# Making part of the first feed-forward block beside the first row tiles

## The chip, the cores and the metric

The kernel runs on all 8 NeuronCores of one Trainium2 chip. Every core gets its own sequence of 2048 rows and runs the same program on it; nothing is exchanged between cores. The metric is device time in microseconds of the slowest core, the median of three runs.

A core has five engines that run side by side and wait for each other through semaphores: TensorE (PE, with its weight load PEld) for matmuls into the eight banks of PSUM, VectorE (DVE), ScalarE (ACT), GpSimd (POOL) and SyncE (SP, which here only issues DMAs). Each engine works through its own list of instructions in order. DMAs issued by SP, ACT and POOL are moved by 16 DMA engines.

## The reference

For each sequence x of 2048 x 1024:

```python
xn = (x - mean) / sqrt(var + 1e-5)              # over the 1024 features
logp = log_softmax(xn);  p = exp(logp)
neg_ent = sum(p * logp)                         # one number a row i
cross = einsum('bid,bjd->bij', p, logp)
attn = softmax(-(neg_ent[:, :, None] - cross))  # over j
attention = einsum('bij,bjd->bid', attn, xn)
gate, up = xn @ w_gate.T / 127, xn @ w_up.T / 127   # int weights, 3072 hidden
ffn = (silu(gate) * up) @ w_down.T / 127
out = x + attention + ffn
```

A softmax over j does not see neg_ent, so the scores are exp(p_i . xn_j - lse_j), and what is divided out is their sum.

## The kernel before

The 2048 rows are 16 tiles of 128 rows; the 1024 features are 8 chunks of 128 (`dc`).

**The first stage** takes the tiles one by one, in steps k = 0 to 17. Tile k is loaded (SP, `load_x`, three in flight), DVE makes mean and variance (`stats`), ACT 1/std (`rstd`), DVE the shift (`neg_mean_rstd`), POOL writes the normalised tile in bf16 (`xntok`), ACT its exponential and the row sum (`exp_tile`), DVE divides (`p_tok`, to `ptile`). Both the normalised tile and p are needed with features on the partitions. The normalised tile is transposed by a DMA (SP, `xnT`). p of the first eight tiles (`EARLY = 8`) is transposed by TensorE (`transp_p`, 8 matmuls against an identity) and copied out of PSUM by DVE (`evac_pT`); p of later tiles is transposed by a DMA.

Between these steps TensorE makes score units (`score`): unit (j, t0, nt) is the scores of key tile j against nt query tiles from t0, 8 matmuls of 128 x 128 by nt x 128 columns. A table made ahead (`score_units`) says at which step k each unit stands, 41 units (`NEARLY`) in the first stage: 18 of 256 columns and 23 of 512. ACT empties a unit with an exponential (`evac_score`), half of a step's units ahead of `exp_tile` of the next step and half behind it. Four PSUM banks are used in turn for the units (`SCORE_BANK`), and a unit waits until the last unit in its bank is emptied. Dummy matmuls (`warm`) run at the start (24), in step 1 (8) and in step 2 (8).

**Attention** (`attend`, 16 tiles in 4 groups, with the remaining 32 score units between them) follows, with no wait of TensorE that the profile shows. Its banks are 2 to 4 and 5 to 7 in turn.

**Feed-forward**: the 3072 hidden units are 6 blocks of 4 chunks of 128. A block has 8 passes `gate_up` (chunk `hcb`, half `th` of the rows), each 16 gate matmuls and 16 up matmuls of 512 columns, then 16 tiles of `down`. ACT makes silu of gate into `scr`, DVE the product into `ex_hd`. The integer weights are cast to bf16 by POOL's DMAs while they are loaded.

In the program `ps` is PSUM, `scr` a buffer of two tiles in f32 that holds the exponentials, later the silu, and `xntok` the normalised rows.

## Time and profile before

| | us |
|---|---|
| median of three runs | 751.55 (750.17 to 751.66) |
| profiled execution, its own time | 750.76 |
| span of the profiled core (core 1) | 749.1 |
| spans of the eight cores | 746.1 to 749.1 |
| TensorE matmul busy | 738.6 (99%) |
| VectorE busy | 244.1 (33%) |
| ScalarE busy | 124.8 (17%) |
| GpSimd busy | 29.0 (4%) |
| chain that ended last | PE 94%, DMA 3% |

The span runs from the first to the last instruction on the slowest core. "Busy" of PE counts matmuls that are in the pipeline, so that it does not say that they run at their peak, and the dummy matmuls count as well. The chain of waits is followed backwards from the last instruction to whatever released it. A row of a timeline gives the start, the duration, the engine, the line and what is written from what, and in brackets how long the engine stood idle before it and what ended that. A row of a table by stretches gives for each engine its busy time and, in brackets, its instructions, then the clock granted to TensorE as a share of 2.4 GHz, the busy share of the DMA engines and what they moved in GB/s.

### The profile page before, as it was taken

To read this page: it belongs to the slowest core of one execution; us is meant where nothing else is said; L and a number is where in the kernel's file an instruction comes from. 1 tells how busy PE (TensorE), PEld (TensorE's weight loads), DVE (VectorE), ACT (ScalarE), POOL (GpSimd) and SP (SyncE) were. 2 spreads that over 40 slices of the span, in tenths; PEclk is the share of its full clock that TensorE was granted. 3 is DMA by queue.
4 is the path that set the end of the run, shared out by engine and by line. 5 is a ranking of instruction groups with operands and counts; after the bars stand their busy time and mean duration, and the time that the engine had idled before them with its cause. 6 is when DMAs were issued, how large, how long until landed. Compare 5 with 4: busy or idle time off the path is not lost.

```text
span 749.1 us, 9346 instructions; the slowest of 8 cores (746.1 to 749.1 us)
## 1 busy us (share of the span) xinstructions
PE 738.6 (99%) x3764; PEld 366.3 (49%) x3764; DVE 244.1 (33%) x301; ACT 124.8 (17%) x204; POOL 29.0 (4%) x38
## 2 busy tenths in 40 slices
PE   8999999999999999999999999999999999999997
PEld 3654664664666444444444444444444444444443
DVE  6753020020122111551137211641147111731156
ACT  5776104104100111001110111001110111001100
POOL 2321000000000100000000000000000000000000
PEclk9999999999999999999999999999999999999999
DMA  9997000000600670621024300730043300000037
GB/s 239 245 178 129 1 0 1 1 1 0 97 18 1 95 130 1 107 35 28 1 43 70 58 1 0 113 55 3 0 66 48 56 1 1 0 1 1 1 153 296
DMA packets 33306, 42.58 MB, mean 57 GB/s; under 512 B 26352, under 2 KB 26608, under 8 KB 30960
## 3 DMA queue, kind: packets, MB, share of 16 engines
q0 software_dynamic: 2592, 18.88, 15.9%
q1 hardware_dynamic: 30240, 22.45, 12.5%
q8 instruction: 31, 0.51, 0.3%
q10 hardware_dynamic: 432, 0.66, 0.2%
q14 instruction: 11, 0.09, 0.1%
HBM read 46.17 MB, written 8.39 MB: 73 GB/s over the span
## 4 chain that ended last, share of the span: by engine, by line
PE 94%; DMA 3%; SPq 1%; issue 1%; DVE 1%; POOL 0%; DVEq 0%; POOLq 0%
PE ps L390 22%; PE ps L404 22%; PE ps L440 22%; PE ps L341 12%; PE ps L367 5%; PE ps L363 5%; PE ps L365 5%; DMA xnT<-xntok 2%; SPq L268 1%; DMA x_sb<-x 1%; SPq L262 0%; POOL xntok L287 0%; PE ps L326 0%; PE ps L430 0%; DVE st_bn L561 0%
## 5 line engine op out<-in xcount | busy, mean ns | idle before, releaser
L404 PE MATMUL ps<-xnT,pT_gu 128*128 128x512 bf16 x768 | 173.6, 379 | 0.0
L390 PE MATMUL ps<-xnT,pT_gu 128*128 128x512 bf16 x768 | 173.6, 379 | 0.0
L440 PE MATMUL ps<-ex_hd 128*128 128x512 bf16 x760 | 165.0, 379 | 0.0
L640 DVE TENSOR_TENSOR ex_hd<-scr,ps 128x1024 bf16<-128x1024 f32 x48 | 58.6, 1221 | 279.9 <-ACT scr L542 279.9
L646 DVE SCALAR_TENSOR_TENSOR x_sb<-ps,x_sb 128x1024 f32<-128x1024 f32 x95 | 115.7, 1224 | 41.4 <-PE ps L440 41.4
L404 PEld LDWEIGHTS ps<-xnT,pT_gu 128*128 128x128 bf16 x768 | 75.1, 98 | 90.6
L390 PEld LDWEIGHTS ps<-xnT,pT_gu 128*128 128x128 bf16 x768 | 75.2, 98 | 90.5
L440 PEld LDWEIGHTS ps<-ex_hd 128*128 128x128 bf16 x760 | 74.4, 98 | 89.7
L542 ACT ACTIVATE scr<-ps 128x1024 f32<-128x1024 f32 x48 | 49.2, 1024 | 413.4 <-PE ps L404 413.4
L341 PE MATMUL ps<-pT_gu,xnT 128*128 128x512 bf16 (+1 forms) x584 | 114.0, 357 | 1.9 <-DMA xnT<-xntok 1.9
L341 PEld LDWEIGHTS ps<-pT_gu,xnT 128*128 128x128 bf16 x584 | 57.5, 99 | 55.9 <-issue 2.8
L367 PE MATMUL ps<-xntok,ex_hd 128*128 128x341 bf16 x256 | 78.9, 308 | 0.0
L363 PE MATMUL ps<-xntok,ex_hd 128*128 128x342 bf16 x256 | 78.9, 308 | 0.0
L365 PE MATMUL ps<-xntok,ex_hd 128*128 128x342 bf16 x256 | 78.9, 308 | 0.0
L509 ACT ACTIVATE ex_hd<-ps,st_nls 128x512 bf16<-128x512 f32 (+1 forms) x73 | 45.2, 632 | 98.9 <-PE ps L341 98.7
L597 DVE RECIPROCAL recd<-ps 128x1 f32<-128x1 f32 x16 | 2.7, 168 | 156.7 <-PE ps L367 156.7
L365 PEld LDWEIGHTS ps<-xntok,ex_hd 128*128 128x128 bf16 x256 | 24.9, 97 | 12.9
L363 PEld LDWEIGHTS ps<-xntok,ex_hd 128*128 128x128 bf16 x256 | 24.9, 97 | 12.9
L367 PEld LDWEIGHTS ps<-xntok,ex_hd 128*128 128x128 bf16 x256 | 24.9, 97 | 12.7
L491 ACT ACTIVATE scr<-x_sb,st_nmr,st_rstd 128x1024 f32<-128x1024 f32 x16 | 19.8, 1239 | 11.9 <-DVE st_nmr L569 11.9
L287 POOL TENSOR_SCALAR xntok<-x_sb,st_rstd,st_nmr 128x1024 bf16<-128x1024 f32 x16 | 19.1, 1195 | 44.5 <-DVE st_nmr L569 44.5
L299 POOL DMA_DIRECT2D pT_gu<-wg x6 | 3.3, 557 | 344.8 <-PE ps L404 217.3
(32 smaller groups left out, 125.4 us busy)
## 6 DMA issues: line engine op xcount, KB each, us to landing
o<-x_sb SPq DMA_DIRECT2D x15, 512.0 KB, 2.8
x_sb<-x SPq DMA_DIRECT2D x14, 512.0 KB, 5.9
pT_gu<-wg POOLq DMA_DIRECT2D x6, 1024.0 KB, 10.2
pT_gu<-wu POOLq DMA_DIRECT2D x6, 1024.0 KB, 16.4
ex_hd<-wd POOLq DMA_DIRECT2D x6, 1024.0 KB, 10.1
x_sb<-x ACTq DMA_DIRECT2D x2, 256.0 KB, 4.6
x_sb<-x SPq DMA_DIRECT2D x2, 256.0 KB, 4.5
xnT<-xntok SPq DMA_TRANSPOSE x16, 4.7
```

The costliest lines, as they stand in the source:

```text
L341: ins = te.matmul(bank(SCORE_BANK[n], nt * 128), xnT_sl(dc, j * 128, 128), pT_sl(dc, t0 * 128, nt * 128), start=(dc == 0), stop=(dc == NDC ...
L363: te.matmul(bank(bk, C3), lhsT, xtok_sl(j, 0, C3), start=st_, stop=sp_)
L365: te.matmul(bank(bk + 1, C3), lhsT, xtok_sl(j, C3, C3), start=st_, stop=sp_)
L367: ins = te.matmul(bank(bk + 2, C3 - 1), lhsT, xtok_sl(j, 2 * C3, C3 - 1), start=st_, stop=sp_)
L390: te.matmul(gate[:, q * 512:(q + 1) * 512], wg_sl(b, dc, hcb), xnT_sl(dc, th * 1024 + q * 512, 512), start=(dc == 0), stop=(dc == NDC - 1))
L404: ins = te.matmul(up[:, q * 512:(q + 1) * 512], wu_sl(b, dc, hcb), xnT_sl(dc, th * 1024 + q * 512, 512), start=(dc == 0), stop=(dc == NDC ...
L440: ins = te.matmul(out[:, q * 512:(q + 1) * 512], hact_sl(hcb, tt * 128, 128), wd_sl(b, hcb, q * 512, 512), start=(hcb == 0), stop=(hcb == ...
L491: a.activation(e32_sl(t), xs(t), AF.Exp, bias=st_nmr[:, t:t + 1], scale=st_rstd[:, t:t + 1], accum_out=st_s[:, t:t + 1]).then_inc(s_exp, 1)
L509: a.activation(ex_sl(sg, j, t0 % 4 * 128, nt * 128), bank(SCORE_BANK[n], nt * 128), AF.Exp, bias=st_nls[:, j:j + 1]).then_inc(s_m1e, 1)
L542: a.activation(e32_sl(idx), unit2((2 * idx) % 4), AF.Silu, scale=S127).then_inc(s_silu, 1)
L640: v.tensor_tensor(out=hact_sl(hcb, th * 1024, 1024), in0=e32_sl(idx), in1=unit2((2 * idx + 1) % 4), op=ALU.mult).then_inc(s_hact, 1)
L646: v.scalar_tensor_tensor(out=xs(tt), in0=unit2(tt % 4), scalar=S127SQ, in1=xs(tt), op0=ALU.mult, op1=ALU.add).then_inc(s_acc, 1)
```

## The change

Gate and up of the first two weight chunks (`AHEAD = 2`, chunks 0 and 1 of block 0) are made for the first 512 rows (`TA = XEARLY * 128`) in the first stage, in eight blocks (tile t, chunk c) of 16 matmuls of 128 columns. They stay in PSUM: gate and up of chunk 0 in banks 2 and 3, of chunk 1 in banks 6 and 7, one quarter of a bank for each tile. Behind the last tile they are copied into `scr` (gate by ACT, up by DVE). ACT makes silu of gate after its last score unit, and DVE the products behind its twelfth attention tile. The first passes of chunks 0 and 1 in block 0 then make only the second 512 columns (`qs = (1,)`).

The weights for this come by two DMAs of POOL with a cast (1 MB read and 512 KB written each, `wa`), into the place of the last two x tiles; x tile 14 is loaded once the last of the blocks is done (`s_ahd`). The normalised tiles 0 to 3 are transposed by TensorE (`transp_xn`) and copied out by ACT (`evac_xnT`), and not by DMAs. Banks 2, 3, 6 and 7 are taken, so score units have banks 0 and 1 up to step 5, and 0, 1 and 5 afterwards; p is transposed through bank 4 alone. The table of score units has none in step 6, and four in steps 7 and 8 (before 1, 5 and 2). The dummy matmuls are 18 at the start and none later. The identity is loaded by ACT's queue ahead of the second half of x tile 1.

```diff
+XEARLY = 4
+AHEAD = 2
+AHEAD_BANK = [(2, 3), (6, 7)]
+TA = XEARLY * 128
+AHEAD_AT = {1: ([], [(0, 0)]), 2: ([(1, 0)], [(0, 1)]),
+            3: ([(1, 1)], [(2, 0), (2, 1)]), 4: ([(3, 0)], [(3, 1)])}
-WARM = {-1: 24, 1: 8, 2: 8}
+WARM = 18
...
-SCORE_BANK = [(0, 1, 6, 7)[n % 4] if n < NEARLY else n % 2
+NTHIRD = sum(len(UNITS_AT[k]) for k in range(XEARLY + 2))
+XN_BANK, P_BANK = 5, 4
+SCORE_BANK = [n % 2 if n < NTHIRD or n >= NEARLY else (XN_BANK, 0, 1)[n % 3]
               for n in range(len(UNITS))]
...
@@ sync
+                if t == NT - AHEAD:
+                    sy.wait_ge(s_ahd, 1)
                 sy.dma_start(out=xs(t), in_=x_r[:, t, :]).then_inc(s_x[t], 16)
...
-                if k < NT:
+                if XEARLY <= k < NT:
                     sy.wait_ge(s_xnc, k + 1)
                     sy.dma_start(
                         out=dc_view(xnT[:, :], k), in_=xtok_sl(k, 0, D),
...
@@ gpsimd
+            def load_ahead(c):
+                o = c * 2 * D
+                g.dma_start(out=wa_sl(c, 0, 0, 2 * D),
+                            in_=wa_hbm[:, o:o + 2 * D]).then_inc(s_wa[c], 16)
+            g.wait_ge(s_xh[0][0], 16)
+            g.wait_ge(s_xh[0][1], 16)
+            load_ahead(0)
             for t in range(NT):
+                if t == 1:
+                    load_ahead(1)
                 g.wait_ge(s_nmr, t + 1)
...
@@ tensor
+            def transp_xn(t):
+                te.wait_ge(s_xnc, t + 1)
+                if t >= 1:
+                    te.wait_ge(s_xnTe, t)
+                for dc in range(NDC):
+                    o = XN_BANK * 1024 + dc * 128
+                    ins = te.transpose(ps_bf[:, o:o + 128],
+                                       xtok_sl(t, dc * 128, 128), sb_id[:, :])
+                ins.then_inc(s_xnTr, 1)
+            def ahead(t, c):
+                if c == 0:
+                    te.wait_ge(s_xnTe, t + 1)
+                if t == 0:
+                    te.wait_ge(s_wa[c], 16)
+                for gu in range(2):
+                    out = bank(AHEAD_BANK[c][gu])[:, t * 128:(t + 1) * 128]
+                    for dc in range(NDC):
+                        ins = te.matmul(out, wa_sl(c, gu, dc * 128, 128),
+                                        xnT_sl(dc, t * 128, 128),
+                                        start=(dc == 0), stop=(dc == NDC - 1))
+                if (t, c) == (XEARLY - 1, AHEAD - 1):
+                    ins.then_inc(s_ahd, 1)
...
@@ tensor, attend
+                if ii < AHEAD:
+                    te.wait_ge(s_gta, ii + 1)
+                    te.wait_ge(s_upa, ii + 1)
...
@@ tensor, gate_up
+                qs = (1,) if b == 0 and hcb < AHEAD and th == 0 else (0, 1)
                 for dc in range(NDC):
-                    for q in range(2):
+                    for q in qs:
...
@@ scalar
+            def evac_xnT(t):
+                a.wait_ge(s_xnTr, t + 1)
+                a.activation(dc_view(xnT[:, :], t), tr_view(XN_BANK * 1024),
+                             AF.Copy).then_inc(s_xnTe, 1)
...
                     rstd(k)
+                if 1 <= k <= XEARLY:
+                    evac_xnT(k - 1)
...
+                if k == NT + 1:
+                    a.wait_ge(s_ahd, 1)
+                    for c in range(AHEAD):
+                        a.wait_ge(s_pc, NT - 1 + c)
+                        a.activation(gate_a(c), bank(AHEAD_BANK[c][0]),
+                                     AF.Copy).then_inc(s_gta, 1)
...
@@ vector
+            v.wait_ge(s_ahd, 1)
+            for c in range(AHEAD):
+                v.wait_ge(s_pc, NT - 1 + c)
+                v.tensor_copy(out=up_a(c), in_=bank(AHEAD_BANK[c][1])).then_inc(
+                    s_upa, 1)
+            for ii in range(12):
+                attend_evac(ii)
+            for c in range(AHEAD):
+                v.wait_ge(s_att, 12)
+                v.wait_ge(s_sila, c + 1)
+                v.wait_ge(s_upa, c + 1)
+                v.tensor_tensor(out=hact_sl(c, 0, TA), in0=gate_a(c),
+                                in1=up_a(c), op=ALU.mult).then_inc(s_ha, 1)
```

TensorE's list at the start of the program, before. L317 are dummy matmuls, L326 the transposes of p, L341 score units (8 matmuls each):

```order
L317 MATMUL ps<-ex_hd 128x512 x24
L326 MATMUL ps<-sb_id,ptile 128x128 x8
L317 MATMUL ps<-ex_hd 128x512 x8
L326 MATMUL ps<-sb_id,ptile 128x128 x8
L317 MATMUL ps<-ex_hd 128x512 x8
L341 MATMUL ps<-pT_gu,xnT 128x256 x8
L326 MATMUL ps<-sb_id,ptile 128x128 x8
L341 MATMUL ps<-pT_gu,xnT 128x256 x8
```

The same stretch now, a few rows further. L528 are dummy matmuls, L377 transposes of the normalised tile, L367 of p, L390 blocks of gate and up (16 matmuls each), L412 score units:

```order
L528 MATMUL ps<-ex_hd 128x512 x18
L377 MATMUL ps<-sb_id,xntok 128x128 x8
L367 MATMUL ps<-sb_id,ptile 128x128 x8
L377 MATMUL ps<-sb_id,xntok 128x128 x8
L390 MATMUL ps<-xnT,x_sb 128x128 x16
L367 MATMUL ps<-sb_id,ptile 128x128 x8
L390 MATMUL ps<-xnT,x_sb 128x128 x16
L377 MATMUL ps<-sb_id,xntok 128x128 x8
L390 MATMUL ps<-xnT,x_sb 128x128 x16
L412 MATMUL ps<-pT_gu,xnT 128x256 x8
```

Three blocks and three transposes of the normalised tile now stand ahead of the first score unit. The third block of these is the first one that uses the second weight chunk.

ScalarE's list in steps 3 and 4 now. L567 and L570 are `rstd`, L585 is `evac_xnT`, L578 `exp_tile`, L590 `neg_lse`, L601 `evac_score`:

```order
L567 ACTIVATE st_lnv<-st_mv,st_eps 128x1 [waits meanvar]
L570 ACTIVATE st_rstd<-st_lnv 128x1 [waits lnvar]
L585 ACTIVATE xnT<-ps 128x8x128 [waits xn_tr]
L578 ACTIVATE scr,st_s<-x_sb,st_nmr,st_rstd 128x1024 [waits neg_mean_rstd,p_tok]
L590 ACTIVATE st_nls<-st_rs 128x1 [waits recip_sum]
L567 ACTIVATE st_lnv<-st_mv,st_eps 128x1 [waits meanvar]
L570 ACTIVATE st_rstd<-st_lnv 128x1 [waits lnvar]
L585 ACTIVATE xnT<-ps 128x8x128 [waits xn_tr]
L601 ACTIVATE ex_hd<-ps,st_nls 128x256 [waits score,neg_lse]
L578 ACTIVATE scr,st_s<-x_sb,st_nmr,st_rstd 128x1024 [waits neg_mean_rstd,p_tok]
```

L585 is new; the exponential of a tile now stands behind the copy of the transposed tile before it.

## Rows read from the trace of the kernel before

**Rows 1.** Spans and mean granted clock of three cores.

```profile
core 0: 748.3 us, clock 0.997
core 1: 749.1 us, clock 0.997
core 3: 746.6 us, clock 1.000
```

**Rows 2.** Timeline of TensorE on core 1, first 60 us.

```profile
1.95 8.18 PE L317 MATMUL ps<-ex_hd 128*128 128x512 bf16 x24 [1.95 <-DVE ex_hd L617]
...
10.60 1.89 PE L317 MATMUL ps<-ex_hd 128*128 128x512 bf16 x8
...
19.59 0.61 PE L326 MATMUL ps<-sb_id,ptile 128*128 128x128 bf16 x8 [1.69 <-DVE ptile L583]
20.78 4.45 PE L341 MATMUL ps<-pT_gu,xnT 128*128 128x256 bf16 x24 [0.59 <-DMA xnT<-xntok]
...
36.83 0.61 PE L326 MATMUL ps<-sb_id,ptile 128*128 128x128 bf16 x8
37.27 20.09 PE L341 MATMUL ps<-pT_gu,xnT 128*128 128x256 bf16 x120
58.63 3.61 PE L341 MATMUL ps<-pT_gu,xnT 128*128 128x512 bf16 x16 [1.26 <-DMA xnT<-xntok]
```

**Rows 3.** A stretch of core 1: busy times, TensorE's granted clock, DMA.

```profile
21.30:24.60 3.30, 3.30 (x18) 2.38 (x17) 2.46 (x7) 2.62 (x9) 1.20 (x1) 0.51 1.06 255
```

**Rows 4.** Timelines, first matmul of attention on cores 1, 0 and 3.

```profile
79.34 0.31 PE L363 MATMUL ps<-xntok,ex_hd 128*128 128x342 bf16 x1
...
78.31 0.31 PE L363 MATMUL ps<-xntok,ex_hd 128*128 128x342 bf16 x1
...
76.41 0.31 PE L363 MATMUL ps<-xntok,ex_hd 128*128 128x342 bf16 x1
```

**Rows 5.** Chain of waits on core 1: two passes of gate and up.

```profile
247.56 3.45 PE ps L390 x16
251.01 3.45 PE ps L404 x16
```

**Rows 6.** Groups by line and shape on core 1, 0 to 80 us.

```profile
L491 ACT ACTIVATE scr<-x_sb,st_nmr,st_rstd 128x1024 f32<-128x1024 f32 x16 | 19.8, 1239 | 11.9 <-DVE st_nmr L569 11.9
L509 ACT ACTIVATE ex_hd<-ps,st_nls 128x512 bf16<-128x512 f32 x23 | 15.6, 683 | 8.5 <-PE ps L341 8.3
L583 DVE TENSOR_SCALAR ptile<-scr,st_rs 128x1024 bf16<-128x1024 f32 x16 | 12.0, 753 | 8.9 <-DMA pT_gu<-ptile 7.1 <-DVE st_rs L576 1.6
L509 ACT ACTIVATE ex_hd<-ps,st_nls 128x256 bf16<-128x256 f32 x18 | 7.9, 468 | 0.7 <-PE ps L341 0.7
L590 DVE COPY pT_gu<-ps 128x1024 bf16<-128x1024 bf16 x8 | 5.4, 676 | 3.6 <-PE ps L326 3.6
```

**Rows 7.** Groups of the whole program: silu of a whole pass.

```profile
L542 ACT ACTIVATE scr<-ps 128x1024 f32<-128x1024 f32 x48 | 49.2, 1024 | 413.4 <-PE ps L404 413.4
```

**Rows 8.** Timeline of ScalarE on core 1: two exponentials of tiles.

```profile
13.21 1.24 ACT L491 ACTIVATE scr<-x_sb,st_nmr,st_rstd 128x1024 f32<-128x1024 f32 x1 [1.04 <-DVE st_nmr L569]
...
16.37 1.24 ACT L491 ACTIVATE scr<-x_sb,st_nmr,st_rstd 128x1024 f32<-128x1024 f32 x1 [1.12 <-DVE st_nmr L569]
```

**Rows 9.** Core 0: the third and fourth loads; a stretch of it.

```profile
6.85 2.40 SPq L253 DMA_DIRECT2D x_sb<-x  x2
...
14.00:16.00 2.00, 2.00 (x12) 1.12 (x11) 1.89 (x5) 0.95 (x2) 0.86 (x1) 0.50 1.09 304
```

**Rows 10.** Core 1: issue of a weight load, the stretch behind it, its landing.

```profile
191.78 0.69 POOL L299 DMA_DIRECT2D pT_gu<-wg  x1 [127.44 <-PE ps L341]
...
192.00:194.00 2.00, 2.00 (x16) 1.33 (x14) 0.00 (x0) 0.00 (x1) 1.01 (x2) 1.00 0.00 0
...
pT_gu<-wg POOLq DMA_DIRECT2D x1, 1024.0 KB, 10.1
pT_gu<-wu POOLq DMA_DIRECT2D x1, 1024.0 KB, 16.3
```

**Rows 11.** Core 1: a stretch with x loads alone.

```profile
6.00:7.00 1.00, 1.00 (x3) 0.30 (x2) 0.18 (x2) 0.50 (x2) 0.00 (x0) 1.00 1.14 404
```

More of the change, by code:

```diff
@@ L146, in build_nc @@
         s_pTd = [sem("pT_in%d" % t) for t in range(NT)]
+        s_wa = [sem("ahead_in%d" % c) for c in range(AHEAD)]
         s_gu = [sem("gu_in%d" % b) for b in range(2)]
@@ L159, in build_nc @@
         s_ate = sem("att_ev")
+        s_upa = sem("up_ahead_ev")
+        s_ha = sem("h_ahead")
         s_hact = sem("hact")
@@ L313, in _ @@
         def _(te):
-            def warm(n):
-                for _i in range(n):
-                    te.matmul(bank(7), ex_sl(1, NT - 1, 0, 128),
-                              ex_sl(1, NT - 1, 0, 512), start=True, stop=True)
             def transp_p(t):
                 te.wait_ge(s_pc, t + 1)
-                if t >= 2:
-                    te.wait_ge(s_pTe, t - 1)
+                if t >= 1:
+                    te.wait_ge(s_pTe, t)
                 for dc in range(NDC):
-                    o = tr_p_bank(t) + dc * 128
+                    o = P_BANK * 1024 + dc * 128
                     ins = te.transpose(ps_bf[:, o:o + 128],
@@ L402, in gate_up @@
                 for dc in range(NDC):
-                    for q in range(2):
+                    for q in qs:
                         ins = te.matmul(up[:, q * 512:(q + 1) * 512],
@@ L447, in _ @@
             te.wait_ge(s_const, 3)
-            warm(WARM[-1])
+            for _i in range(WARM):
+                te.matmul(bank(7), ex_sl(1, NT - 1, 0, 128),
+                          ex_sl(1, NT - 1, 0, 512), start=True, stop=True)
             te.wait_ge(s_id, 16)
@@ L458, in _ @@
                     transp_p(k - 1)
+                front, behind = AHEAD_AT.get(k, ([], []))
+                for t, c in front:
+                    ahead(t, c)
+                if k < XEARLY:
+                    transp_xn(k)
+                for t, c in behind:
+                    ahead(t, c)
                 for _u in range(units - before):
@@ L461, in _ @@
                     n += 1
-                warm(WARM.get(k, 0))
             for sg in range(NSG):
@@ L511, in evac_score @@
                              bias=st_nls[:, j:j + 1]).then_inc(s_m1e, 1)
-            for t in range(2):
-                a.dma_start(out=xs(t)[:, 512:1024],
-                            in_=x_r[:, t, 512:1024]).then_inc(s_xh[t][1], 16)
+            a.dma_start(out=xs(0)[:, 512:1024],
+                        in_=x_r[:, 0, 512:1024]).then_inc(s_xh[0][1], 16)
+            a.dma_start(out=sb_id[:, :], in_=id_hbm[:, :]).then_inc(s_id, 16)
+            a.dma_start(out=xs(1)[:, 512:1024],
+                        in_=x_r[:, 1, 512:1024]).then_inc(s_xh[1][1], 16)
             a.wait_ge(s_const, 1)
@@ L639, in _ @@
                     v.wait_ge(s_m3, idx + 1)
+                    o = TA if b == 0 and hcb < AHEAD and th == 0 else 0
                     v.tensor_tensor(
-                        out=hact_sl(hcb, th * 1024, 1024), in0=e32_sl(idx),
-                        in1=unit2((2 * idx + 1) % 4),
+                        out=hact_sl(hcb, th * 1024 + o, D - o),
+                        in0=e32_sl(idx)[:, o:D],
+                        in1=unit2((2 * idx + 1) % 4)[:, o:D],
                         op=ALU.mult).then_inc(s_hact, 1)
```

50 lines of the change are left out of this document (41 added, 9 removed).

## The prediction

> **What bounds the kernel now.** I read the spans of the cores first, then the chain of waits, then the timeline of TensorE in the first 80 us, because the change adds work there and takes it out at 247 us.
>
> From the first attention matmul on, TensorE never waits. Core 1 starts attention at 79.34 us, core 0 at 78.31, core 3 at 76.41 [rows 4], and their spans are 749.1, 748.3 and 746.6 [rows 1]: the difference is 669.8, 670.0 and 670.2. So the span is the end of the first stage plus a tail of 670 us made of matmuls alone. The time after the change is (a) where attention starts on the worst core and (b) how much shorter the tail is.
>
> In the first stage the reader is to see two halves. Until 20.78 us TensorE has gaps: dummies from 1.95 to 10.1, eight more at 10.60 (two such groups, 1.89 each), idle 1.69 before 19.59 and 0.59 before 20.78 [rows 2]. From 20.78 on it is full. Check: 41 units stand in the stage. A 512-column unit takes 1.73 (two of them are a row of 3.45 for 16 matmuls [rows 5]); the 120 matmuls of 20.09 us are 8 such units and 7 of 256 columns, so a narrow one takes (20.09 - 13.8) / 7 = 0.90 [rows 2]. Whole stage: 23 x 1.73 + 18 x 0.90 = 56.0. From 20.78, 39 units (54.2) and four transposes of p (37.27 - 36.83 = 0.45 each, 1.8) remain, so 56.0, ending at 76.8. Attention really starts at 79.34. Of the 2.5 between, 1.26 is the wait for a transposed tile at 58.63 [rows 2] and 1.65 is half of the 3.3 us in which the granted clock was 0.51, that is the 1.2 GHz level [rows 3]; the rest is rounding. Whatever is put ahead of the point from which TensorE is full is free only as far as the gaps reach; beyond that it costs its full length.
>
> **The change part by part.**
>
> Removed from the tail: 2 chunks x 2 (gate, up) x 8 = 32 matmuls of 512 columns. 16 take 3.45 [rows 5], so 6.9 us, all on the path. Those passes become half as long, 3.45 us, and ACT needs under its 1.02 [rows 7] for a shorter silu; nothing new is late there. The silu and the products of the first 512 rows lie in the attention stage, where both engines are mostly idle: nothing.
>
> Added to the first stage: 8 blocks of 16 matmuls of 128 columns. A block is not in the trace; the nearest row is a transposition, 8 such matmuls in 0.45, so 0.9 a block and 7.2 in all. Below, a 128-column matmul cannot beat a quarter of a 512-column one (0.216 / 4), 6.9 in all; above, at the lower clock, twice that. Four transpositions of the normalised tile: 1.8. Together 9.0 us of TensorE work against 6.9 removed. So the change gains only what falls into gaps, and the gaps must carry more than 2.1 us.
>
> How much do the gaps carry? Follow the worst kind of core. On core 0 the first tile lands late: SP issues the fourth tile's load, which waits for it, only at 6.85 [rows 9]. POOL's first weight load waits for that same tile. Such a load starts to move 2.2 us after its issue at the earliest (issued at 191.78, nothing moved until 194 [rows 10]); I take 2.5, so 9.4. A full weight tensor lands 10.1 after its issue, and the one behind it 16.3 after an issue 0.7 later [rows 10], so a tensor takes 6.9 of transfer and 0.7 for the rest (2.5 + 6.9 + 0.7 = 10.1). The two new loads are half a tensor each, 6.9 together. They share the DMA engines with the x tiles, which alone move at 404 GB/s [rows 11], 1.3 us a tile. Bounds for the landing of the second chunk: 9.4 + 6.9 + 0.7 = 17.0 if x gives way, 9.4 + 13.8 + 0.7 = 23.9 if x takes half of the time all along. Between them I take two x tiles (2.6 us) moved in that stretch, which is what the pipeline uses up at its 3.16 us a tile [rows 8]: 19.6.
>
> That second chunk is what block (0, 1) waits for, and behind it on TensorE's list stand all score units. Ahead of it are 2 blocks, 2 transpositions of p and 3 of xn (about 4.1 us of work): these fall into gaps, partly at 1.2 GHz, as core 0 shows 0.50 from 14 to 16 us already with its dummies [rows 9]. The half clock costs nothing while the chunk is being waited for.
>
> From 19.6 on TensorE is full. Left are 6 blocks (5.4), one transposition of xn (0.45), six of p (2.7) and 56.0 of units: 64.6. The stage would end at 84.2 without stalls.
>
> Stalls: units now have two banks up to step 5, then three, where there were four. ACT works in order. I walked steps 3 to 9 with the durations of [rows 6] (exponential 1.24, emptying 0.47 and 0.68, p 0.75, copy of p 0.68). The third unit of step 5 needs the bank of the first one of that step, which ACT empties only behind the exponential of tile 5, and that stands behind the unit of step 4 on ACT's list: 0.8. The first unit of step 7 needs the bank of the 512-column unit just before it (step 6 has none to stand between): 1.0. A full bank is met again in steps 8 and 9: 0.7 and 0.6. Sum 3.1; from below 0, if ACT is ahead of my walk, from above 5. That is 87.3. The wait of 1.26 goes, since TensorE is later than the DMA transposes then. Step 10 onwards is unchanged, with ACT as close to full as before.
>
> Costed at nothing: the copy of xn by ACT, about 1.02 like the PSUM read of [rows 7], fits in the 1.04 to 1.12 us that ACT idles before each tile's exponential [rows 8]; uncovered, it delays a tile by 0.8 once. Four DMA transposes fewer, x loads not tied to them, the identity ahead of half a tile on ACT's queue (0.4 on tile 1): all beside the wait for the weights. The wait of x tile 14 for the last block: the block stands in step 4, the load in step 9. The copies of gate and up at the end (ACT 0.7 each, DVE alike) run while 10 us of units are still queued.
>
> Sum: 87.3 against 79.34 is +8.0; tail -6.9; net +1.1. The profiled execution took 750.76, which gives 751.9; the median of the runs shown lies 0.8 above it, so 752.7 as a median.
>
> A rule that speaks on the bounds: the Trainium skill, "DMA: Bandwidth & Descriptors", section "Queues, rings and completion order", says that each DMA engine goes round the queues that have work, a whole packet at a time. With eight rows to a packet on both sides, and rows of 0.43 us of an engine for the weights (3.45 x 16 / 128) against 0.16 for x, the weights would get 0.73 of the time; this estimate of mine puts the second chunk at 19.6 as well, and by the rule the end at 23.9 would fall away, and rival 2 with it. No row before shows x and weight loads side by side.
>
> **The rivals.**
>
> 1. *Weights early, few stalls* (faster). If x gives way, the second chunk lands at 17.0, but tile 2's transposition is not done before 17.5 on core 0 (1.2 GHz, first tile late), so the stage resumes at 17.5; with half of the stalls it ends at 17.5 + 64.6 + 1.5 = 83.6, net 4.3 - 6.9 = -2.6: 749.0. For it: every stall of my walk hangs on a few tenths. Against: the walk has ACT over 90% busy in steps 6 to 9. With no stalls at all, 747.4; that is the floor of this mechanism.
>
> 2. *Weights late* (slower). The mechanism is one wait, block (0, 1) for the second chunk, with x taking half of the DMA time: 23.9 + 64.6 + 2 = 90.5, net +4.3: 755.9. Each microsecond of landing later is one of time, and the change breaks even at a landing of 18.5. For it: x loads 5 to 8 are no longer held by transposes and are issued as fast as tiles land. Against: the longer rows of the weights.
>
> 3. *All of it hides* (faster). The stage ends no later than now, and 6.9 come back: 744.7. Against: TensorE has 9.0 us more to do, between 10.1 and 20.78 the rows show 3.8 of dummies and 2.3 of idle time, and it is full behind them; it needs a hidden reserve that the rows don't show.
>
> **How the numbers follow.** Likeliest case (0 to +3 around +1.1, own range 751.5 to 754.5): 0.40. Rival 1: 0.32. Rival 2: 0.20. Rival 3: 0.08. A measurement of this kernel tells 0.2%, 1.5 us, from no change. Faster by more: 0.22 of rival 1 and all of rival 3, 0.30. Within: 0.18 of the likeliest and 0.10 of rival 1, 0.28. Slower: 0.22 of the likeliest and rival 2, 0.42. The range 748.0 to 756.2 leaves out rival 3, the end of rival 1 and the late end of rival 2, together under 0.2.
>
> **What the profile would show.** Right: TensorE idle before the first block of the second chunk, ended by its DMA, at 19 to 20 us on cores like core 0; attention starting at 86 to 89 us; the first passes of gate and up at 1.73 for 8 matmuls; short idles of TensorE before score units in steps 5 to 9 ended by ACT. Wrong: attention starting before 84 (the stalls or the wait for the weights are not there) or after 90 (weights late); waits of DVE or ACT for x tiles 3 to 6, which I have at nothing; the half clock lasting behind 20 us, which would add half of its length.

## The result and the profile after

The changed kernel takes 753.57 us in the median (753.28 to 753.95), the kernel before 751.66 beside it; the ratio is 1.0031, with a 95% interval of 1.0018 to 1.0044. By the ratio it is slower by 2.3 us (1.4 to 3.3 by the interval), and 1.1 were predicted. The ratio is taken over the executions in which no half of the chip ran at a lower clock, so it is not the quotient of the two medians. The loss may be nearer to the upper end: in three later jobs, with 17 to 26 executions each, the kernel before took 750.16 to 750.36, and against those the same 753.57 would be 3.2 to 3.4 slower. The profiled execution took 753.93 us; its slowest core was core 2 with a span of 752.4.

The page of the changed kernel (core 2): the span, the busy times, the groups of gate and up, and the two weight loads.

```profile
span 752.4 us, 9608 instructions; the slowest of 8 cores (749.9 to 752.4 us)
PE 737.0 (98%) x3870; PEld 371.6 (49%) x3870; DVE 246.3 (33%) x305; ACT 129.2 (17%) x212; POOL 30.1 (4%) x40
L481 PE MATMUL ps<-xnT,pT_gu 128*128 128x512 bf16 x752 | 170.1, 379 | 0.0
L467 PE MATMUL ps<-xnT,pT_gu 128*128 128x512 bf16 x752 | 170.1, 379 | 0.0
x_sb<-wa POOLq DMA_DIRECT2D x2, 512.0 KB, 10.1
```

Gate and up have 16 matmuls each less than before (752 for 768). Attention begins on the eight cores at 87.66, 88.03, 87.95, 87.12, 87.56, 87.44, 88.56 and 88.19 us, a mean of 87.8. Before it began at 78.31, 79.34, 77.65, 76.41, 78.38, 76.11, 77.86 and 76.01, a mean of 77.5 (three of them are [rows 4]). So the first stage ends 10.3 us later in the mean, and the latest core 9.2 later than the latest before.

TensorE's last row ends the tail (core 1 before, then core 2 of the changed kernel):

```profile
742.95 1.90 PE L430 MATMUL ps<-ex_hd 128*128 128x512 bf16 x12
...
744.65 1.90 PE L509 MATMUL ps<-ex_hd 128*128 128x512 bf16 x12
```

From the start of attention to the end of that row it is 665.5 us before and 658.6 now, the same on all eight cores to 0.01 us: the tail gives back 6.9. From there to the end of the span the last stores take 4.2 to 4.8 us before and 4.2 to 5.8 in this execution.

The timeline of TensorE on core 2 of the changed kernel, from the dummies to attention, answers to [rows 2]:

```profile
1.95 6.57 PE L528 MATMUL ps<-ex_hd 128*128 128x512 bf16 x18 [1.95 <-DVE ex_hd L729]
...
13.37 0.61 PE L367 MATMUL ps<-sb_id,ptile 128*128 128x128 bf16 x8 [2.96 <-DVE ptile L695]
14.91 1.01 PE L377 MATMUL ps<-sb_id,xntok 128*128 128x128 bf16 x8 [0.94 <-POOL xntok L334]
16.28 1.87 PE L390 MATMUL ps<-xnT,x_sb 128*128 128x128 bf16 x16 [0.35 <-DMA x_sb<-wa]
...
18.79 1.91 PE L390 MATMUL ps<-xnT,x_sb 128*128 128x128 bf16 x16
...
21.07 1.06 PE L390 MATMUL ps<-xnT,x_sb 128*128 128x128 bf16 x16
...
24.62 1.95 PE L390 MATMUL ps<-xnT,x_sb 128*128 128x128 bf16 x32
...
33.53 2.76 PE L412 MATMUL ps<-pT_gu,xnT 128*128 128x256 bf16 x16 [0.73 <-ACT ex_hd L601]
...
37.33 2.76 PE L412 MATMUL ps<-pT_gu,xnT 128*128 128x512 bf16 x16 [0.59 <-ACT ex_hd L601]
...
41.57 3.94 PE L412 MATMUL ps<-pT_gu,xnT 128*128 128x256 bf16 x24 [0.17 <-ACT ex_hd L601]
...
49.91 38.21 PE L412 MATMUL ps<-pT_gu,xnT 128*128 128x256 bf16 x200 [0.47 <-ACT ex_hd L601]
87.95 0.31 PE L438 MATMUL ps<-xntok,ex_hd 128*128 128x342 bf16 x1
```

L377 transposes xn, L367 p, L390 are the blocks, L412 score units. Three things are to be seen. The row at 21.07 is block (0, 1), the first of the second chunk, with no wait in front of it on this core. The blocks at 16.28 and 18.79 take 1.87 and 1.91 us, the later ones 1.95 for two: the first ones ran at the lower clock. And from 33 us on four waits for ScalarE stand ahead of score units, 2.0 us in all. From block (0, 1) to attention it is 66.9 us.

On core 6, the latest one, the weights are in the chain:

```profile
16.18 1.86 PE L390 MATMUL ps<-xnT,x_sb 128*128 128x128 bf16 x16 [1.19 <-DMA x_sb<-wa]
...
21.70 1.05 PE L390 MATMUL ps<-xnT,x_sb 128*128 128x128 bf16 x16 [1.01 <-DMA x_sb<-wa]
...
88.56 0.31 PE L438 MATMUL ps<-xntok,ex_hd 128*128 128x342 bf16 x1
```

Again 66.9 us. Three cores (1, 6, 7) wait for the second chunk at block (0, 1), which starts at 20.25 to 21.70 on the eight, in the mean at 20.9. Six cores wait for the first chunk, 0.2 to 1.2 us.

By stretches on core 2 (columns as in [rows 3]), the clock and the DMA engines:

```profile
10.00:20.00 10.00, 5.75 (x60) 5.22 (x58) 6.88 (x17) 5.83 (x14) 2.57 (x3) 0.70 1.02 218
...
17.00:20.00 3.00, 3.00 (x31) 3.00 (x30) 1.60 (x5) 1.74 (x6) 0.80 (x1) 0.50 1.04 273
...
22.00:26.00 4.00, 4.00 (x68) 3.91 (x66) 2.54 (x8) 3.17 (x8) 0.75 (x2) 1.00 0.99 260
```

Between 17 and 20 us TensorE is full and at 0.50, the 1.2 GHz level; the idle time before that was 2.96 and 0.94 us. From 22 us on it is at 1.00. The DMA engines are full all through.

Why p of tile 0 came only at 13.37 stands in VectorE's timeline (core 2):

```profile
11.29 0.69 DVE L673 BATCH_NORM_STATS2 st_bn<-x_sb 128x6 f32<-128x512 f32 x1 [2.38 <-DMA x_sb<-x]
...
12.47 0.75 DVE L695 TENSOR_SCALAR ptile<-scr,st_rs 128x1024 bf16<-128x1024 f32 x1
```

The second half of x tile 1, behind the identity on ScalarE's queue, landed at 11.3, and the division that makes p of tile 0 stands behind it on VectorE's list.

### The profile page after: what moved, and what is told of

Its sections match the earlier page's. It is cut to its first block, busy times and chain, and to the rows that moved or that the text cites. A ratio compares the mean times of both kernels' runs of the same rounds, so it can differ in the third digit from the quotient of the medians.

```text
span 752.4 us, 9608 instructions; the slowest of 8 cores (749.9 to 752.4 us)
## 1 busy us (share of the span) xinstructions
PE 737.0 (98%) x3870; PEld 371.6 (49%) x3870; DVE 246.3 (33%) x305; ACT 129.2 (17%) x212; POOL 30.1 (4%) x40
## 3 DMA queue, kind: packets, MB, share of 16 engines
q0 software_dynamic: 2880, 19.92, 16.9%
## 4 chain that ended last, share of the span: by engine, by line
PE 95%; DMA 2%; issue 1%; ACT 0%; DVE 0%; DVEq 0%; ACTq 0%; POOLq 0%
PE ps L519 22%; PE ps L467 22%; PE ps L481 22%; PE ps L412 14%; PE ps L440 5%; PE ps L442 5%; PE ps L438 5%; DMA x_sb<-wa 1%; PE ps L390 1%; DMA x_sb<-x 1%; PE ps L367 0%; PE ps L509 0%; ACT ex_hd L601 0%; PE ps L377 0%; ACT scr L578 0%
## 5 line engine op out<-in xcount | busy, mean ns | idle before, releaser
L481 PE MATMUL ps<-xnT,pT_gu 128*128 128x512 bf16 x752 | 170.1, 379 | 0.0
L467 PE MATMUL ps<-xnT,pT_gu 128*128 128x512 bf16 x752 | 170.1, 379 | 0.0
L768 DVE TENSOR_TENSOR ex_hd<-scr,ps 128x1024 bf16<-128x1024 f32 (+1 forms) x48 | 57.6, 1199 | 274.0 <-ACT scr L654 274.0
L654 ACT ACTIVATE scr<-ps 128x1024 f32<-128x1024 f32 (+1 forms) x48 | 48.3, 1005 | 468.8 <-PE ps L481 468.8
L481 PEld LDWEIGHTS ps<-xnT,pT_gu 128*128 128x128 bf16 x752 | 73.6, 98 | 88.7
L467 PEld LDWEIGHTS ps<-xnT,pT_gu 128*128 128x128 bf16 x752 | 73.6, 98 | 88.6
L412 PE MATMUL ps<-pT_gu,xnT 128*128 128x512 bf16 (+1 forms) x584 | 112.7, 353 | 2.1 <-ACT ex_hd L601 2.0
L412 PEld LDWEIGHTS ps<-pT_gu,xnT 128*128 128x128 bf16 x584 | 56.5, 98 | 55.9 <-issue 3.6
L601 ACT ACTIVATE ex_hd<-ps,st_nls 128x512 bf16<-128x512 f32 (+1 forms) x73 | 45.1, 631 | 103.1 <-PE ps L412 103.0
L442 PEld LDWEIGHTS ps<-xntok,ex_hd 128*128 128x128 bf16 x256 | 24.9, 97 | 12.7
L578 ACT ACTIVATE scr<-x_sb,st_nmr,st_rstd 128x1024 f32<-128x1024 f32 x16 | 19.7, 1234 | 5.1 <-DVE st_nmr L681 5.1
```

The source lines that it names most:

```text
L412: ins = te.matmul(bank(SCORE_BANK[n], nt * 128), xnT_sl(dc, j * 128, 128), pT_sl(dc, t0 * 128, nt * 128), start=(dc == 0), stop=(dc == NDC ...
L442: ins = te.matmul(bank(bk + 2, C3 - 1), lhsT, xtok_sl(j, 2 * C3, C3 - 1), start=st_, stop=sp_)
L467: te.matmul(gate[:, q * 512:(q + 1) * 512], wg_sl(b, dc, hcb), xnT_sl(dc, th * 1024 + q * 512, 512), start=(dc == 0), stop=(dc == NDC - 1))
L481: ins = te.matmul(up[:, q * 512:(q + 1) * 512], wu_sl(b, dc, hcb), xnT_sl(dc, th * 1024 + q * 512, 512), start=(dc == 0), stop=(dc == NDC ...
L578: a.activation(e32_sl(t), xs(t), AF.Exp, bias=st_nmr[:, t:t + 1], scale=st_rstd[:, t:t + 1], accum_out=st_s[:, t:t + 1]).then_inc(s_exp, 1)
L601: a.activation(ex_sl(sg, j, t0 % 4 * 128, nt * 128), bank(SCORE_BANK[n], nt * 128), AF.Exp, bias=st_nls[:, j:j + 1]).then_inc(s_m1e, 1)
```

## The experiments

Eleven kernels, each timed in five rounds against the kernel before. Attention start is the mean of the eight cores in the profiled execution; the last column is that mean less 77.5, plus the tail of TensorE (-6.9 with two chunks, -3.45 with one, 0 without), and is the difference that these two alone would give.

| kernel | median, us | before beside it | ratio, 95% interval | attention start | start and tail |
|---|---|---|---|---|---|
| the change | 753.57 | 751.66 | 1.0031 (1.0018 to 1.0044) | 87.8 | +3.4 |
| e1_x1_first | 754.35 | 750.36 | 1.0053 (1.0041 to 1.0065) | 88.8 | +4.4 |
| e2_dummies | 753.72 | 750.36 | 1.0042 (1.0029 to 1.0055) | 87.5 | +3.0 |
| e3_no_loads | 751.77 | 750.36 | 1.0019 (1.0010 to 1.0028) | 85.6 | +1.2 |
| e4_banks_only | 753.94 | 750.36 | 1.0045 (1.0033 to 1.0057) | 80.9 | +3.4 |
| e5_one_chunk | 750.30 | 750.16 | 1.0004 (0.9995 to 1.0013) | 81.2 | +0.2 |
| e8_one_chunk_3banks | 753.39 | 750.16 | 1.0040 (1.0027 to 1.0053) | 84.5 | +3.5 |
| e6_third_bank | 752.26 | 750.16 | 1.0027 (1.0017 to 1.0038) | 86.3 | +1.8 |
| e7_later_chunk | 750.85 | 750.16 | 1.0008 (0.9998 to 1.0017) | 84.9 | +0.5 |
| e9_two_all | 750.31 | 750.32 | 1.0001 (0.9992 to 1.0010) | 84.5 | +0.1 |
| e10_one_all | 748.99 | 750.32 | 0.9982 (0.9973 to 0.9991) | 79.9 | -1.0 |
| e11_one_x2 | 749.25 | 750.32 | 0.9992 (0.9983 to 1.0001) | 79.2 | -1.8 |

The tail with one chunk is 662.05 us on the cores of e5 and e10, 3.45 less than before. For ten of the twelve kernels the last column is within 0.5 us of the difference that the ratio gives: the end of the first stage and the tail explain the times. It is 1.1 too high for the change, whose kernel before was measured slower than in the later jobs, and says 1.2 too much gain for e11, whose profiled execution (748.36) was its fastest.

### The start: the late tile, the clock, the loads

**e1_x1_first** puts x tile 1 ahead of the identity again.

```diff
-            a.dma_start(out=sb_id[:, :], in_=id_hbm[:, :]).then_inc(s_id, 16)
             a.dma_start(out=xs(1)[:, 512:1024], ...)
+            a.dma_start(out=sb_id[:, :], in_=id_hbm[:, :]).then_inc(s_id, 16)
```

> The changed kernel with one swap on ScalarE's queue: the second half of x tile 1 is loaded ahead of the identity, as the order was before. Theory A (the start is late because the second half of tile 1 lands at 11.2 us and holds VectorE, and with it p of tile 0 until 13.4): the first transposition of p comes 1 to 2 us earlier, but the first weight chunk (16.3 on core 2) and the second (21.1 to 21.7 on cores 1, 6 and 7) stay where they are, so attention starts at 87 to 88 as now (mean of cores 87.8) and the time stays within 0.7 us of 753.6. Theory B (the tiles' chain sets the start, the weights do not): attention starts 1 to 2 us earlier, time 752. If the identity lands later than the first normalised tile, the first transposition waits for it and A and B both lose a little.

Slower by 4.0 us. Core 2:

```profile
10.62 0.61 PE L377 MATMUL ps<-sb_id,xntok 128*128 128x128 bf16 x8 [3.23 <-DMA sb_id<-ident]
...
17.20 1.87 PE L390 MATMUL ps<-xnT,x_sb 128*128 128x128 bf16 x16 [3.41 <-DMA x_sb<-wa]
...
22.09 1.06 PE L390 MATMUL ps<-xnT,x_sb 128*128 128x128 bf16 x16
```

The wait for p of tile 0 is gone, it comes two microseconds earlier (transposed at 11.23), and nothing is won. Attention starts 1.0 us later in the mean. The wait turns into one for the identity and one of 3.41 us for the first weight chunk. The late half of tile 1 was not what held the stage; the weights were next, and on this core 0.9 later than in the change. Why they are later was not tried.

**e2_dummies** keeps TensorE busy: 20 dummies at the start, 12 ahead of p of tile 0, 4 behind it, 3 behind the transposition of tile 1.

> The changed kernel with dummy matmuls put back in TensorE's idle time: 20 at the start, 12 and 4 around the first transposition of p, 3 behind the second one of xn. Theory A (half clock): between 15 and 21 us the granted clock is at the 1.2 GHz level (0.66 to 0.72 on the mean of 10 to 20 us) and two blocks take 1.7 to 1.9 instead of 0.95 each; with the dummies it is at 1.00, TensorE reaches the third block 2 to 3 us earlier where the second weight chunk has landed by then, and attention starts 1 to 2 us earlier on most cores, time about 752. Theory B (the weight loads bound the slowest cores): cores like 6 and 7, which wait 0.95 to 1.0 us for the second chunk even now, gain nothing, and the time of the slowest core stays at 753.2 to 753.6.

On core 2 the granted clock is 1.00 throughout, the rows of the first blocks read 1.05 and 1.06 where they read 1.87 and 1.91, and the time is that of the change (ratios 1.0042 and 1.0031, with intervals that overlap; attention 0.4 earlier). Core 2 tells where it went:

```profile
17.09 1.06 PE L390 MATMUL ps<-xnT,x_sb 128*128 128x128 bf16 x16
...
20.78 1.05 PE L390 MATMUL ps<-xnT,x_sb 128*128 128x128 bf16 x16 [2.18 <-DMA x_sb<-wa]
```

All eight cores now wait for the second chunk, 1.2 to 3.0 us, and block (0, 1) starts at 19.4 to 21.5, mean 20.4. That is 0.5 us earlier than in the change, so the lower clock had been hidden in that wait almost whole. The test is not quite clean, since the longer wait can itself bring the lower clock. On core 6, the slowest of this execution, it did:

```profile
21.00 1.55 PE L390 MATMUL ps<-xnT,x_sb 128*128 128x128 bf16 x16 [2.51 <-DMA x_sb<-wa]
22.34 1.92 PE L412 MATMUL ps<-pT_gu,xnT 128*128 128x256 bf16 x8
```

The granted clock was 0.56 there from 21 to 24 us, and from block (0, 1) to attention it is 68.5 us, where the other seven cores and the change have 66.9: 1.6 us on the core that sets the time.

**e3_no_loads** fills the place of the two chunks with a constant by GpSimd in place of the loads; gate and up of the first two chunks for 512 rows are then of a constant and not of the weights.

> The changed kernel without its two weight loads: GpSimd fills their place with a constant at the start, so gate and up of the first two chunks for the first 512 rows are computed from that constant, and everything else is as in the changed kernel. What the loads cost by their landing and by what they take from the x tiles goes. Theory A (loads matter): x tile 1 lands as before, p of tile 0 is there at 10 to 12 us, no wait for weights, and attention starts 2.5 to 4 us earlier than 87.8 on the mean, 84 to 85; time 750 to 751. Theory B (TensorE's work and the bank stalls set it, the loads hide): attention at 87, time 753. My prediction's own arithmetic with a resume at 17.5 gives 17.5 + 64.6 + 3 = 85.1.

Attention starts 2.2 us earlier than in the change, and the kernel is still 1.4 us slower than before. Theory A had 750 to 751 and attention at 84 to 85, theory B 753 and 87; it lies between them. By the ratios the loads cost 0.9 us of 2.3, by the attention starts 2.2 of 3.4; in neither reading all of the loss. Without them what is left is the late first half, the clock and the waits for ScalarE (0.73, 0.58, 0.17, 0.15 and 0.47 on core 2), as in the change.

### The banks

**e4_banks_only** is the kernel before with the banks of the change and nothing else of it.

```diff
-SCORE_BANK = [(0, 1, 6, 7)[n % 4] if n < NEARLY else n % 2
+NTHIRD = 7
+SCORE_BANK = [n % 2 if n < NTHIRD or n >= NEARLY else (5, 0, 1)[n % 3]
...
-            return (4 + t % 2) * 1024
+            return 4 * 1024
```

> The kernel before with only its banks as in the change: score units in two banks for the first seven, then three (5, 0, 1), and p transposed through bank 4 alone; nothing else changed. Theory A (bank stalls cost what I walked): in the changed kernel TensorE waits for ScalarE before score units 5 to 6 times between 32 and 50 us, 2.8 us in all (gaps of 0.9, 0.75, 0.3, 0.25 and 0.6 on core 2). Here, in another order of units, 1.5 to 3.5 us: attention starts at 79 to 81 on the mean instead of 77.5, time 753 to 755. Theory B (the stalls only appear because the change made ScalarE late): attention at 77.5 to 78.2, time 751.5 to 752.2.

3.6 us slower. Its waits on core 2:

```profile
22.27 1.91 PE L342 MATMUL ps<-pT_gu,xnT 128*128 128x256 bf16 x16 [0.65 <-DVE pT_gu L591]
...
25.83 2.76 PE L342 MATMUL ps<-pT_gu,xnT 128*128 128x256 bf16 x15 [1.21 <-ACT ex_hd L510]
29.58 3.63 PE L342 MATMUL ps<-pT_gu,xnT 128*128 128x512 bf16 x24 [0.54 <-ACT ex_hd L510]
...
42.68 17.50 PE L342 MATMUL ps<-pT_gu,xnT 128*128 128x256 bf16 x97 [0.47 <-ACT ex_hd L510]
```

The wait of 0.65 for VectorE is 0.54 on the same core of the kernel before; the others are new. Taking the banks from the score units, with no work added and none removed, costs as much as the whole change does.

**e5_one_chunk** makes one chunk ahead (`AHEAD = 1`), whose gate and up need two banks, so the units keep four; **e8_one_chunk_3banks** is the same with the banks of the change.

```diff
-AHEAD = 2
+AHEAD = 1
...
-SCORE_BANK = [n % 2 if n < NTHIRD or n >= NEARLY else (XN_BANK, 0, 1)[n % 3]
+SCORE_BANK = [(0, 1, 6, 7)[n % 4] if n < NEARLY else n % 2      # e5 alone
```

> The changed kernel with one weight chunk made ahead instead of two: half of the added blocks (3.6 us), half of what the tail gives back (3.45), one weight load of 1 MB, and banks 6 and 7 free again, so score units have four banks (0, 1, 6, 7). From the third block to the start of attention the changed kernel takes 66.9 us on every core and in every variant, against 64.6 of pure work, so 2.3 us and a little more are stalls. Theory A (work is zero-sum, bank stalls and the weight wait are the loss): attention starts at 87.8 - 3.6 - 2.7 - 0.5 = 81.0 on the mean, tail 666.5, time 0.5 us below or equal to the kernel before. Theory B (the loss lies in the start, transposing xn on TensorE and late tiles, which stays): attention at 83 or later, time 1.5 us above the kernel before.

> As the one-chunk kernel, but with the banks of the change (two for the first seven units, then three). Against its twin it isolates the banks. Theory A (bank stalls): attention starts 2 to 3 us later than in the twin, with idles of TensorE that ScalarE ends before score units in steps 5 to 9. Theory B (with 3.6 us less on TensorE ScalarE is not late and the stalls vanish): within 0.5 us of the twin.

One chunk with four banks is even with the kernel before; with the banks of the change it is slower than that by 3.1 us (753.39 less 750.30, in one job), 2.7 by the two ratios, 3.3 by the attention start. Core 2 of e5, then of e8:

```profile
23.85 1.06 PE L387 MATMUL ps<-xnT,x_sb 128*128 128x128 bf16 x16
...
80.72 0.31 PE L435 MATMUL ps<-xntok,ex_hd 128*128 128x342 bf16 x1
```

```profile
25.47 1.05 PE L387 MATMUL ps<-xnT,x_sb 128*128 128x128 bf16 x16
...
30.95 2.76 PE L409 MATMUL ps<-pT_gu,xnT 128*128 128x256 bf16 x16 [1.07 <-ACT ex_hd L598]
...
34.70 2.76 PE L409 MATMUL ps<-pT_gu,xnT 128*128 128x512 bf16 x16 [0.54 <-ACT ex_hd L598]
...
85.32 0.31 PE L435 MATMUL ps<-xntok,ex_hd 128*128 128x342 bf16 x1
```

No wait for a bank stands ahead of the first of these rows, the last block. From there to attention e5 takes 56.9 us and e8 59.7 in the mean of the cores, so the banks account for 2.8 of the 3.3, and 0.5 was there before. With or without the new work the banks cost about 3 us (2.7 to 3.6). The waits of e8 on core 2 for ScalarE are 1.07, 0.54, 0.21 and 0.47, 2.3 us; e5 has one, of 0.34. Part of what is missing to 2.8 is that a wait costs more from start to start than its bracket shows: in the change a transposition of 0.45 starts at 32.19 and the next unit at 33.53, 0.89 us where the bracket has 0.73.

**e6_third_bank** gives the units bank 5 one step earlier, right behind its last transposition of xn.

```diff
-NTHIRD = sum(len(UNITS_AT[k]) for k in range(XEARLY + 2))
+NTHIRD = sum(len(UNITS_AT[k]) for k in range(XEARLY + 1))
```

> The changed kernel with the third score bank (5) in use from step 5 on instead of step 7; the last copy of a transposed xn has left it by then. Theory A: the two longest idles of TensorE (0.73 before the third unit of step 5, 0.59 before the first unit of step 7) go, and the stretch from the third block to attention shrinks from 66.9 to 65.5 or so; time 1.0 to 1.5 us below the changed kernel, ratio to the kernel before about 1.0015. Theory B (ScalarE as a whole is too slow there, a bank only moves the wait): 66.5 or more, ratio about 1.003.

752.26: 2.1 us over the kernel before, attention 1.6 earlier than in the change. The ratio, 1.0027, is not told apart from 1.0031; only the profile shows the gain. On core 2 the waits of 0.73 and 0.59 are gone, and a new one stands in step 7:

```profile
39.49 3.63 PE L412 MATMUL ps<-pT_gu,xnT 128*128 128x256 bf16 x24 [1.21 <-ACT ex_hd L601]
```

Step 6 has no units, so ScalarE has none to empty around the exponential in step 7, while TensorE makes three units in that time, and the fourth wants the bank of the first. From block (0, 1) to attention it is 66.0 us against 66.9: only 0.9 of the 1.6 us are the bank, and the rest is an earlier block (0, 1) in this execution.

### Other places for the same work

**e7_later_chunk** is e6 with the dummies of e2, and with block (0, 1) one step later, behind a score unit and p of tile 2, so that the second chunk has more time.

```diff
-AHEAD_AT = {1: ([], [(0, 0)]), 2: ([(1, 0)], [(0, 1)]),
-            3: ([(1, 1)], [(2, 0), (2, 1)]), 4: ([(3, 0)], [(3, 1)])}
+AHEAD_AT = {1: ([], [(0, 0)]), 2: ([(1, 0)], []),
+            3: ([(0, 1)], [(2, 0), (1, 1)]), 4: ([(3, 0)], [(2, 1), (3, 1)])}
```

> The changed kernel with the third bank from step 5, the dummy matmuls put back as in the earlier run, and the first block of the second weight chunk moved from step 2 to behind the first score unit of step 3, the others of that chunk behind it, so that the second load has some 1.5 to 2 us more to land and the clock is full when the work comes. Theory A (each of the three causes costs what it showed: late second load up to 2.2 us beside a full clock, banks 1.3): attention starts at 87.8 - 1.3 - 1.5 = 85 on the mean and at 86 to 87 on the slowest core; ratio to the kernel before 0.9995 to 1.001. Theory B (something else, such as the tiles' chain through ScalarE, takes the place of the wait): the same attention start as with the third bank alone.

750.85, which can't be told from the kernel before. The wait for the second chunk is 0.3 to 0.8 us or none, where e2 has 1.2 to 3.0.

**e9_two_all** moves the first blocks of both chunks back once more, and has the units of step 6 where the kernel before has them. **e10_one_all** is the same with one chunk and four banks. **e11_one_x2** is e10 with x tile 2 issued once the first half of tile 0 has landed.

```diff
+AHEAD_AT = {2: ([], [(0, 0), (1, 0)]),
+            3: ([(0, 1)], [(2, 0), (1, 1)]), 4: ([(3, 0)], [(2, 1), (3, 1)])}   # e9
+AHEAD_AT = {2: ([], [(0, 0), (1, 0)]), 3: ([], [(2, 0)]), 4: ([(3, 0)], [])}    # e10, e11
...
-max(k - 1 if k <= XEARLY + 1 else k - 2, 0)
+max(k - 1 if k <= 6 else k - 2, 0)
...
+            sy.wait_ge(s_xh[0][0], 16)                                          # e11 alone
             load_x(2)
```

> Two chunks ahead, with everything that the runs so far point to: third bank from step 5, dummies for the clock, the first blocks of both weight chunks behind the work that does not need them, and the old table of score units for step 6 (unit (4, 0) there, so that ScalarE has units to empty in step 7, where the last run showed one wait of 1.21 us). Theory A (these are the causes and they add): the wait of 1.21 and most of 0.47 go, attention starts at 84.9 - 1.4 = 83.5 on the mean, tail 663, ratio to the kernel before 0.998 to 1.000. Theory B (TensorE is no longer the bound in steps 3 to 8, VectorE and ScalarE are, and each wait taken away comes back behind another): 84.5 or later, ratio 1.0005 or more.

> One chunk ahead with four banks, the dummies, its first block behind work that does not need the weights, and the old table for step 6. The one-chunk kernel started attention at 81.1 on the mean with a tail 3.5 shorter than before, ratio 1.0004. Theory A (the half clock and the empty step cost it 0.7 and 0.3): 80.0 on the mean, ratio 0.9985 to 0.9995. Theory B (the tiles' chain, late by x tile 1, sets it): unchanged at 81, ratio 1.000.

> As the last one, and x tile 2 is issued only once the first half of tile 0 has landed, so that tiles 0 and 1 have the DMA engines first. In the changed kernel the second half of tile 1 lands at 11.2 us, VectorE waits 2.4 us for it, and p of tile 0 reaches TensorE at 13.4 instead of 10.2 to 12.1 before. Theory A (tile 1's lateness holds the chain of tiles): first transposition of p at 11 to 12, attention 1 us earlier than in the last kernel, ratio 0.997 to 0.9985. Theory B (tile 2 then comes later by as much, or the weights do): no change or 0.5 us later.

e9 is even with the kernel before, 750.31. Attention starts at 84.5, as theory B had it, and the ratio of 1.0001 lies between the two theories. e10 takes 748.99 against 750.32, ratio 0.9982 (0.9973 to 0.9991): 1.3 us faster than the kernel before, and 3.7 than the change by the two ratios (0.9982 against 1.0031). e11 is not told apart from either: holding back tile 2 brings nothing in the time, although attention starts 0.7 us earlier than in e10 in the profiled executions. Core 2, the rows of e9 first, then e10:

```profile
17.25 1.95 PE L390 MATMUL ps<-xnT,x_sb 128*128 128x128 bf16 x32
...
46.77 13.61 PE L412 MATMUL ps<-pT_gu,xnT 128*128 128x256 bf16 x81 [0.47 <-ACT ex_hd L610]
...
84.70 0.31 PE L438 MATMUL ps<-xntok,ex_hd 128*128 128x342 bf16 x1
```

```profile
17.47 1.95 PE L387 MATMUL ps<-xnT,x_sb 128*128 128x128 bf16 x32
...
79.60 0.31 PE L435 MATMUL ps<-xntok,ex_hd 128*128 128x342 bf16 x1
```

No weight load is waited for in either, on any core. TensorE waits 0.5 us for ScalarE in e9, in one place (0.8 in two on core 2), and not at all in e10. Two chunks start attention 4.6 us later than one, and the tail gives 3.45 of it back: the second chunk is four blocks at 0.89, 3.6 us on an engine already full, and these waits. The first chunk of e10 costs 2.4 us of start for 3.4 of tail, because its work lies partly in the gaps in which the kernel before had dummies. Which of the moves in e7 to e10 (dummies, place of the blocks, step 6) brought how much was not taken apart: e10 and e5 differ in all three, and by 1.3 us.

## Why the prediction came out as it did

The direction and the likeliest case held (751.5 to 754.5, measured 753.57), by a sum in which one term was too small, one too large and a comparison a little kind. That the net error is only 1 to 2 us is partly luck, as the errors of items 4 and 6 have opposite signs.

1. **Span as start plus tail.** Held; see the last column of the table.
2. **Tail -6.9.** Measured 6.9 on every core. The first passes stand in the chain as forecast, 1.73 us for 8 matmuls:

```profile
256.16 1.73 PE ps L467 x8
257.89 1.73 PE ps L481 x8
```

3. **8 blocks at 0.9, four transpositions at 0.45.** Held from 22 us on: 32 matmuls from 24.62 to the next unit at 26.41, 0.89 a block.
4. **Landing of the second chunk at 19.6: this step failed.** On the one kernel where every core waits for it (e2) it lands at 19.4 to 21.5, on core 6 of the change at 21.7. GpSimd issued the first load there at 6.91, much as taken (6.85), so it is 14.8 us from the first issue to the second landing, where the sum had 2.5 + 6.9 + 0.7 + 2.6 = 12.7. The term "x tiles moved in that stretch" was 2.6 us and is 4.7. Two things are in it and were not told apart: x takes more of the DMA engines, and the second load is issued 3.2 us behind the first, since it stands behind the normalising of tile 0 (first and second issue, core 2):

```profile
6.40 0.66 POOL L323 DMA_DIRECT2D x_sb<-wa  x1 [5.70 <-DMA x_sb<-x]
8.47 1.18 POOL L334 TENSOR_SCALAR xntok<-x_sb,st_rstd,st_nmr 128x1024 bf16<-128x1024 f32 x1 [1.41 <-DVE st_nmr L681]
9.61 0.58 POOL L323 DMA_DIRECT2D x_sb<-wa  x1
```

   The sum treated the two as back to back, which the diff did not allow. The rows speak for the first cause: on core 6 the first chunk landed at 16.18, 9.3 us after its issue, where the sum's own terms without x give 2.5 + 3.45 + 0.7 = 6.65, so the whole 2.6 for x was used up before the second load's place on the list could matter. That load was issued at 10.13, 6 us ahead of the first one's landing.

5. **"The half clock costs nothing while the chunk is being waited for."** Nearly held (block (0, 1) starts 0.5 us earlier in e2, attention 0.4), but the profile is not the one forecast: on five of eight cores no wait for the second chunk is left to see, since the slower blocks and the late p of tile 0 use it up. A reader who looks for that wait alone would have called the step wrong; only e2 shows it. As soon as the weights are given time, the clock should count, which is why e7 to e11 keep the dummies; no run took them out again.
6. **Stalls of 3.1 at four places.** Places right in the main (steps 5, 7, between 7 and 8, and 9), sizes 0.73, 0.59, 0.17 and 0.47, so 2.0 for 3.1; what is left from block (0, 1) to attention is 66.9, not 67.7. The reason given was wrong: the walk had ScalarE over 90% busy in steps 6 to 9, and from 34 to 49 us it was busy 10.21 of 15 us, 68%. The wait of 0.59 before 37.33, followed on core 2 from its start:

```profile
32.19 0.61 PE L367 MATMUL ps<-sb_id,ptile 128*128 128x128 bf16 x8
32.91 0.69 DVE L702 COPY pT_gu<-ps 128x1024 bf16<-128x1024 bf16 x1 [1.64 <-PE ps L367]
34.82 1.24 ACT L578 ACTIVATE scr<-x_sb,st_nmr,st_rstd 128x1024 f32<-128x1024 f32 x1 [1.07 <-DVE st_nmr L681]
36.15 1.03 ACT L601 ACTIVATE ex_hd<-ps,st_nls 128x256 bf16<-128x256 f32 x2
...
34.00:49.00 15.00, 14.10 (x109) 9.29 (x107) 10.82 (x25) 10.21 (x24) 4.58 (x4) 1.00 0.92 185
```

   The bank is free once ScalarE's row at 36.15 is done. That row stands behind an exponential, the exponential waits for VectorE's shift, the shift stands behind the copy of p, and the copy waits for TensorE's own transposition. By these rows it is the order over three engines that makes the wait, and not a full ScalarE.
7. **Identity ahead of half of tile 1, "0.4 on tile 1".** Wrong in size: the half landed at 11.3 on core 2 (10.4 to 11.3 on the eight) and held VectorE 2.38 us, and p of tile 0 with it. It cost nothing because the weights were later still (e1). The copy of xn takes 1.02 us and the exponentials of tiles 1 and 2 still begin 3.15 apart (13.79 and 16.94), but that of tile 3 begins 5.3 later, at 22.25, since the copy ahead of it waits 2.49 us for TensorE's transposition; no run shows that this cost anything. VectorE waits for no later x tile up to 50 us, as taken.
8. **Before and after on the slowest core.** The sum set the slowest core before, 79.34, against a walk of a late core: +8.0, measured +9.2 there (2.1 late from item 4, less 0.8 from item 6, with 0.1 of rounding) and +10.3 in the mean. The cores before lie 3.3 us apart and the cores after 1.4. Why the spread shrinks was not tried; it makes a loss of 10.3 in the mean one of 9.2 at the latest core, and 9.2 less 6.9 is the 2.3 of the ratio. The slowest core of the changed kernel was in fact core 2, which started attention 0.6 ahead of core 6 and ended later by its last stores.

Of the rivals, *weights early* needs them at 17.0; even with no load at all (e3) the kernel is slower by 1.4 us, so its 749.0 was not to be had in this order of work: block (0, 1) starts at 19.17 there on core 2, held by p of tile 0 and the lower clock. *Weights late* had the right sign; of its 4.3 us of delay in the landing (23.9 for 19.6) 2.1 came, on the latest core. *All of it hides* falls with the start of attention 10.3 us later, and with e9 against e10: from 20 us on, a block costs its full length.

The rule of the Trainium skill ("DMA: Bandwidth & Descriptors", "Queues, rings and completion order") that each DMA engine goes round its queues a whole packet at a time gave me an estimate of 0.73 of the time for the weights and the same 19.6. Worked out from core 6 it is 6.9 us of weights in the 6.9 + 4.7 us between, a share of 0.59 if nothing was lost to the later second issue. No row here shows the order of the packets; the estimate of 0.73 is what the measurement speaks against.
